# Pairwise bilinear products: which engine turns a finished PSUM fill into an output row

### What is the reference?

```python
idx_i, idx_j = np.triu_indices(32, k=1)
vi = inputs[:, idx_i, :]                      # inputs [2048, 32, 64] float32
vj = inputs[:, idx_j, :]
vidots = jnp.einsum('bpd,pde->bpe', vi, W)    # W [496, 64, 64]
return vidots * vj                            # [2048, 496, 64]
```

### Which lines change?

VectorE multiplies all 31 fills of each tile. ScalarE keeps only the turns, GpSimd only makes the identity matrix, and the store waits for one semaphore instead of two.

```diff
-TO_SCALAR = (2, 6, 10, 14, 18, 22, 26)
...
-        multiplied = sem("multiplied")
...
             def store(tile, c):
                 last = ((c + 1) * CHUNK - 1) // FILL
-                by_vector = PLACE["products", tile, max(n for n in range(last + 1) if n not in TO_SCALAR)]
+                by_vector = PLACE["products", tile, last]
                 sp.wait_ge(freed[by_vector % SLOTS], by_vector // SLOTS + 1)
-                sp.wait_ge(multiplied, tile * len(TO_SCALAR) + sum(n <= last for n in TO_SCALAR))
...
         @block.scalar
-                elif which in TO_SCALAR:
-                    wait_for_fill(act, n)
-                    wait_for_ring(act, tile, which, waited)
-                    for lo, hi, at in ring_runs(tile, which * FILL, (which + 1) * FILL):
-                        last = nc.scalar.copy(in_ring(at, hi - lo), in_psum(n % SLOTS, lo, hi))
-                    last.then_inc(freed[n % SLOTS], 1)
...
         @block.vector
-                if kind == "turn" or which in TO_SCALAR:
+                if kind == "turn":
                     continue
...
         @block.gpsimd
-            pool.wait_ge(x_loaded[0], 16)
-            for tile in range(TILES):
-                for fill in TO_SCALAR:
-                    n = PLACE["products", tile, fill]
-                    pool.wait_ge(freed[n % SLOTS], n // SLOTS + 1)
-                    for first, end, at in ring_runs(tile, fill * FILL, (fill + 1) * FILL):
-                        for lo, hi in runs(first, end, PAIRS):
-                            here = in_ring(at + lo - first, hi - lo)
-                            last = nc.gpsimd.tensor_tensor(here, here, right_factors(tile, lo, hi), ALU.mult)
-                    last.then_inc(multiplied, 1)
```

More of the change, by code:

```diff
@@ L240, in _ @@
         def _(act):
-            waited = set()
             for n, (kind, tile, which) in enumerate(ORDER):
```

### What does the profiler show before the change?

One profiled execution on the slowest core, in us unless ns is written; L12 is line 12 of the kernel. 1 busy time (PEld: TensorE's weight loads), 2 busy tenths in 40 slices (PEclk: granted clock), 3 DMA queues, 4 the chain that ended last, 5 costly groups with the idle time before them and its releaser, 6 DMA issues.

```text
span 682.3 us, 7809 instructions
## 1 busy us (share of the span) xinstructions
PE 546.2 (80%) x3136; PEld 355.2 (52%) x3136; DVE 470.3 (69%) x816; ACT 211.4 (31%) x209; POOL 273.5 (40%) x182
## 2 busy tenths in 40 slices
PE   4959888798887898697985989769888698889750
PEld 3646555555445465364653756446464555556430
DVE  1938777568757687487865788648787487778660
ACT  3423431233331334232332324323331233314210
POOL 0634444254442534325342344524535344444530
PEclk9979998799988989889999889989999799989995
DMA  8999999999999999999999999999999999999995
GB/s 345 434 435 431 427 437 427 431 429 430 426 426 429 435 426 416 434 429 422 424 388 429 435 423 428 396 437 423 440 418 393 428 437 420 422 421 422 416 417 249
DMA packets 12851, 285.44 MB, mean 418 GB/s; under 512 B 1424, under 2 KB 1424, under 8 KB 1936
## 3 DMA queue, kind: packets, MB, share of 16 engines
q1 hardware_dynamic: 12816, 284.96, 98.4%
HBM read 24.90 MB, written 260.05 MB: 418 GB/s over the span
## 4 chain that ended last, share of the span: by engine, by line
DMA 73%; DVE 10%; PE 7%; ACT 4%; POOL 2%; issue 1%; DVEq 0%; SPq 0%
DMA y<-ring 73%; DVE ring L273 10%; PE psum L200 5%; POOL ring L291 2%; PE psum L185 1%; ACT x_t L249 1%; ACT x_t L250 1%; ACT x_t L251 1%; ACT ring L256 1%; DMA x_sb<-x 1%; DVEq L237 0%; DVEq L100 0%; SPq L159 0%
## 5 line engine op out<-in xcount | busy, mean ns | idle before, releaser
L273 DVE TENSOR_TENSOR ring<-psum,x_sb 128x1024 f32<-128x1024 f32 (+15 forms) x816 | 470.3, 652 | 192.2 <-DMA y<-ring 163.9
L200 PE MATMUL psum<-w_sb,x_t 64*128 64x512 f32 (+7 forms) x2880 | 513.7, 498 | 106.9 <-DVE ring L273 95.2
L200 PEld LDWEIGHTS psum<-w_sb,x_t 64*128 64x128 f32 x2880 | 327.1, 198 | 273.7 <-DVE ring L273 178.0
L291 POOL TENSOR_TENSOR ring<-ring,x_sb 128x1024 f32<-128x1024 f32 (+5 forms) x176 | 272.8, 1566 | 383.1 <-ACT ring L256 383.1
L256 ACT COPY ring<-psum 128x1024 f32<-128x1024 f32 x112 | 113.4, 1012 | 387.3 <-PE psum L200 291.1
L249 ACT COPY x_t<-psum 128x1024 f32<-128x1024 f32 x32 | 32.4, 1012 | 54.4 <-PE psum L185 54.4
L185 PEld LDWEIGHTS psum<-ident,x_sb 128*128 128x128 f32 x256 | 28.1, 143 | 30.4 <-DVE ring L273 19.4
L185 PE MATMUL psum<-ident,x_sb 128*128 128x128 f32 x256 | 35.8, 284 | 6.5 <-DMA x_sb<-x 5.5
L250 ACT COPY x_t<-psum 64x1024 f32<-64x1024 f32 x32 | 32.3, 1008 | 0.4
L251 ACT COPY x_t<-psum 64x1024 f32<-64x1024 f32 x32 | 32.1, 1003 | 0.4
L249 ACT ACT_TABLE_LOAD x1 | 1.3, 1283 | 0.7 <-PEq L305 0.7
## 6 DMA issues: line engine op xcount, KB each, us to landing
y<-ring SPq DMA_DIRECT2D x64, 3968.0 KB, 18.1
x_sb<-x SPq DMA_DIRECT2D x15, 1024.0 KB, 23.0
w_sb<-w SPq DMA_DIRECT2D x4, 1024.0 KB, 12.3
w_sb<-w SPq DMA_DIRECT2D x2, 1280.0 KB, 19.0
w_sb<-w SPq DMA_DIRECT2D x1, 768.0 KB, 7.6
x_sb<-x SPq DMA_DIRECT2D x1, 544.0 KB, 4.6
w_sb<-w SPq DMA_DIRECT2D x1, 512.0 KB, 5.5
x_sb<-x SPq DMA_DIRECT2D x1, 480.0 KB, 6.2
```

The costliest lines, as they stand in the source:

```text
L200: product = nc.tensor.matmul(in_psum(slot, lo, hi), x_t[rows, entry(LEFT[lo], h), :], w_sb[rows, col:col + (hi - lo) * D], start=True, sto ...
L273: last = nc.vector.tensor_tensor(in_ring(at + lo - first, hi - lo), in_psum(n % SLOTS, lo, hi), right_factors(tile, lo, hi), ALU.mult)
L291: last = nc.gpsimd.tensor_tensor(here, here, right_factors(tile, lo, hi), ALU.mult)
```

### How fast was the old version?

| | before |
|---|---|
| median of 3 runs | 684.22 us |
| profiled execution, its own time | 684.43 us |
| span of the profiled execution | 682.3 us |
| TensorE matmul busy | 546.2 us (80%) |
| VectorE busy | 470.3 us (69%) |
| GpSimd busy | 273.5 us (40%) |
| ScalarE busy | 211.4 us (31%) |
| bytes moved | 285.44 MB, mean 418 GB/s |
| share of the chain that ended last | DMA of the stores 73%, VectorE 10%, TensorE 7%, ScalarE 4%, GpSimd 2% |

### What was expected?

The prediction took the stores to bound the kernel, with VectorE's 649 us (12.9 + 616 + 9.7 + 10) below the 682.3 us span. So it expected no change: 684.6 us, range 682.8 to 690.

### What happened to the run time?

Change in run time: -0.14%.

The changed kernel took 683.26 us (median of 20 runs, 682.96 to 684.00), the kernel before 684.24 us in the same series (20 runs, 684.03 to 684.79). The ratio is 0.9986, with a 95% interval of 0.998 to 0.9993: 0.14% faster, small but clear of zero.

A forecast was written before the change was run, and what follows sets the result against it.

The forecast's parts named there:

- the stores bound the kernel: Whole span: DMA engines taken for 98.4%, VectorE idle 163.9 us waiting for a ring chunk to be stored; end stays with stores.
- the stores' beat stays as it is: Storing of chunks: bytes stored do not change, so two chunks keep 19.5 us, 9.7 us each; no change, near 684 us.
- VectorE's new work: VectorE's 176 more products: about 146 us by its own durations, raising it from 470.3 to about 616 us, 9.6 us a chunk.
- The forecast's sum for a kernel that VectorE bounds: Whole kernel: 12.9 + 616 + 9.7 for the last store + 10 us of ending = 649 us, below the 682.3 us span.
- the risk of the other side: First two and last four tiles: VectorE has almost nothing to spare and may starve the stores; about 690 us, slower 0.35.
- The feared ending: Last 16 chunks: TensorE falls to half clock after a wait, VectorE starves, DMA engines run dry; about 690 us, slower 0.35.
- The lead of about 8 us: Ring chunks: each is issued about 8 us before the DMA engines need it, about 18 us from issue to landing.

### Where the prediction was right, and the step that failed

**That the stores bound the kernel was right, and it is the main cause of the outcome.** The DMA engines' queue is taken for 98.4% of the span in both kernels. The change gave VectorE 128.0 us more work and moved the time by 1 us only, because VectorE's waits for stores shrank by 116.4 us, from 163.9 to 47.5. The 386 us of work taken from GpSimd and ScalarE had hardly been on the path: 603.5 us of GpSimd products added beside the changed kernel cost 0.9 us.

**That the stores' beat stays as it is because the bytes stored do not change is the step that failed.** The bytes did not change, but the beat did: two tiles took 82.40 us before and 82.27 after, which over eight pairs would be 1.0 us; 0.98 us was measured (684.24 to 683.26; ratio 0.9986, 0.998 to 0.9993). The forecast put this term at nothing, because the bytes are the same. Its 684.6 us (682.8 to 690) was 1.3 us too high and leaned to the slower side, for a small effect that went to the faster one.

The runs showed part of the reason: in these recorded runs each instruction carried out beside the stores, on GpSimd and it seems on ScalarE too, costs them about 2 ns. 1873 more instructions that moved almost no bytes lengthened the changed kernel by 4.3 us (2.3 ns each), and a loop that carried out many from little code lengthened two tiles by 1.33 us (2.1 ns each, waits and branches counted like the rest). The change leaves 238 instructions out (7809 to 7571); at 2.3 ns that is 0.55 us of the 0.98. These are not products, of which both kernels have 992: they are ScalarE's 112 copies and 126 waits on semaphores (226 of them in the trace before, 100 after). The nearest test of them is the changed kernel with 112 copies by ScalarE put back where nobody waits for them, 225 instructions: it took 0.49 us more, 2.2 ns each. GpSimd's products alone, put back where nobody waits for them (289 instructions), cost 0.76 us, 2.6 ns each; and GpSimd's products taken out of the kernel before (177 instructions) gave 0.56 back, 3.2 ns each. These three times are known only to some tenths of a microsecond. So by count somewhat more than half of the microsecond is accounted for. The remaining 0.4 us stay open: the kernel before without GpSimd's products was still 0.28 us above the changed one with only 61 instructions more, at 2.3 ns 0.14 us.

That it is not GpSimd's traffic in SBUF is shown: 603.5 us of GpSimd products in place of 273.1, with the same number of instructions, took 684.22 us against 684.07. The Trainium skill says the same in "SBUF — State Buffer", section "Who interferes with whom": a DMA is not slowed by what a compute engine does in SBUF. By that rule this run costs nothing for its bytes, and the trace agrees within 0.15 us. That it is not the fetch of code is shown too: the loop had 11 packets on the instruction queue, as few as the kernel before, and the longest beat of all (83.60 us for two tiles); and with ScalarE's copies beside the changed kernel, two tiles took 82.34 us with three fetches and 82.34 with one.

What it is in an instruction that costs the stores something was not settled. A candidate is the record that the profiler keeps of each; every run here was recorded, so none can show the kernel without it. The Trainium skill describes in "NOTIFIC — Programmer's Manual", section "The programming model", that such records are written over AXI into a ring in DRAM or HBM, which is where the stores go; no run here shows it. If this candidate is right, part of the gain belongs to the measurement.

**VectorE's new work was over-sized.** The forecast added the mean durations of the shapes and got 146 us, 616 in all. It measured 128.0 us, 598.3 in all. Neighbouring products overlap in the trace: the mean of one times the count gives 680 us for the 992 products of the changed kernel (0.685 us each), but the time in which at least one of them ran is 598.3 us. A duration times a count is therefore an upper bound, here by 14%. The forecast's sum for a kernel that VectorE bounds, 649 us, becomes 631, still far from 683. A chunk took VectorE 9.4 us in the last tiles and not 9.6, against 9.67 of the stores. The miss was on the safe side and changed nothing in where the bound lies, but it made the risk of the other side look larger than it was.

**The feared ending did not come.** The forecast gave 0.35 to a slower kernel, above all by TensorE losing its clock after a wait and VectorE starving. The mean granted clock of TensorE rose from 0.936 to 0.959 instead, and its idle time before products fell from 106.9 us, as the kernel before has it, to 68.9:

```profile
L200 PE MATMUL psum<-w_sb,x_t 64*128 64x512 f32 (+7 forms) x2880 | 513.7, 498 | 106.9 <-DVE ring L273 95.2
```

VectorE waited 15.7 us for TensorE where it had waited 28.0. The lead of about 8 us was sized right: the last stores still took 18.0 to 19.1 us from issue to landing at a beat of 9.67.

### What carries over to other kernels?

When one resource is taken for 98% of the span, moving work between engines is worth nothing of its own size; ask only whether the engine that receives it still keeps the beat with a lead, and price its work by the union of busy time, not by the mean of one times the count. In such a kernel read the beat between two like waits of the traces: it repeats to a few hundredths of a microsecond and shows a change of 0.15% that the totals of two profiles alone can't place. And where effects of a microsecond are at stake, count the instructions of all engines, also those that nobody waits for, and remember that a recorded run can't tell the kernel's own cost from that of the recording.

### What did the runs show of the hardware that was not expected?

- In recorded runs an instruction on GpSimd that nobody waits for costs a kernel bound by stores 2.1 to 2.3 ns, out of a loop or written out, though it moves 4 bytes a partition (687.60 against 683.26 us with 1873 more; 83.60 against 82.27 us for two tiles in the loop).
- GpSimd can read two operands from SBUF and write a third for 603.5 us of a 683 us kernel, at 2357 ns for each 128x1024 product, and the products of VectorE beside it, which read PSUM and SBUF, keep their times: VectorE was busy for 598.3 us without GpSimd's products and for 598.5 with 603.5 us of them.
- A pass of a loop on GpSimd with one 128x1 product and a drain takes 0.55 us (0.62 near 640 us), of which the product is 0.19.
